# A joined-block solver and a state chain: other queues for loads and stores, weights one matrix per tile, norms in four parts

## What was changed

The first group's solved blocks are loaded half by SP and half by ScalarE, all later groups by SP alone; the solved blocks of the first half are stored by GpSimd as soon as they are solved, those of the second half by SP after the last load. The buffers `low` lie in two tensors (`XS0`, `QS0`) that exist until later, and the last two groups' stores are waited for in phase_d, ahead of the first inverse of the second half, and no longer at the end of phase_t. The experts' weights are loaded one matrix per tile from the fourth tile on. The norms of 22 tiles are worked out in four parts, in four steps of the chain instead of one.

```diff
@@ -359,10 +359,11 @@
         sem = lambda n: c.enter_context(nc.semaphore("t_" + n))
         own = sb("own", [P, room]); Tm = sb("Tm", [P, 2, C, H, C])
         later = [sb(f"later{i}", [P, 4, D]) for i in range(2)]; Tf = [sb(f"Tf{i}", [P, 2, 2, P]) for i in range(2)]
-        A = [sb(f"A{i}", [P, 4, 4, P]) for i in range(2)]; low = [sb(f"low{i}", [P, 4, D]) for i in range(2)]
+        A = [sb(f"A{i}", [P, 4, 4, P]) for i in range(2)]
+        low = [T[n][:].bitcast(F32).rearrange("p (c n) -> p c n", c=4) for n in ("XS0", "QS0")]; tail_stored = T["tail_stored"]
         psA = ps("psA", [P, 4, 512]); psB = [ps(f"psB{i}", [P, 2, D]) for i in range(2)]; psT = [ps(f"psT{i}", [P, 2, 2, P]) for i in range(2)]
         chain = sem("chain"); zeroed = sem("zeroed"); cleared = sem("cleared"); pchain = sem("pchain"); t_ready = sem("t_ready")
-        z_stored = sem("z_stored"); d_stored = sem("d_stored")
+        z_stored = sem("z_stored"); d_stored = sem("d_stored"); first_stored = sem("first_stored")
         l_loaded = [sem(f"l_loaded{i}") for i in range(2)]; turned = sem("turned"); turned_kept = sem("turned_kept")
         a_done = sem("a_done"); a_kept = sem("a_kept"); b_done = sem("b_done"); b_kept = sem("b_kept"); low_stored = [sem(f"low_stored{i}") for i in range(2)]
         block = c.enter_context(nc.Block())
@@ -374,11 +375,18 @@
 
         by_half = tn.rearrange("(x f t) (g n) -> f g x t n", f=2, t=C, g=2)
 
-        def load_group(eng_q, eng, m):
+        def store_solved(eng, hf, signal):
+            for b in range(B):
+                x0 = (b * L + hf * HALF) // WT
+                for f in range(2):
+                    eng.dma_start(by_half[f, f, x0:x0 + HALF // WT],
+                                  Tm[64 * b + f:64 * b + 64:2, hf].rearrange("p t h i -> p t (h i)")).then_inc(signal, 16)
+
+        def load_group(eng, m, c0, c1):
             hf, s = m // 4, m % 2
             if m >= 2:
-                eng_q.wait_ge(a_done, 8 * (m - 1))
-            for cc in range(4):
+                eng.wait_ge(a_done, 8 * (m - 1))
+            for cc in range(c0, c1):
                 x = 32 * (m % 4) + 8 * cc
                 eng.dma_start(later[s][:, cc], Tm[x:x + 8, hf].rearrange("x t h i -> x t (h i)")).then_inc(l_loaded[s], 16)
 
@@ -388,14 +396,10 @@
             sp.dma_start(by_half[1, 0], Tm[:, 1].rearrange("p t h i -> p t (h i)")).then_inc(z_stored, 16)
             for hf in range(2):
                 sp.wait_ge(t_ready, hf + 1)
-                load_group(sp, sp, 4 * hf + 1)
-                load_group(sp, sp, 4 * hf + 3)
-                for b in range(B):
-                    x0 = (b * L + hf * HALF) // WT
-                    for f in range(2):
-                        sp.dma_start(by_half[f, f, x0:x0 + HALF // WT],
-                                     Tm[64 * b + f:64 * b + 64:2, hf].rearrange("p t h i -> p t (h i)")).then_inc(d_stored, 16)
-            sp.wait_ge(d_stored, 16 * 8)
+                for k in range(4):
+                    load_group(sp, 4 * hf + k, 0, 2 if hf + k == 0 else 4)
+            store_solved(sp, 1, d_stored)
+            sp.wait_ge(d_stored, 16 * 4)
 
         @block.gpsimd
         def _(pool):
@@ -417,21 +421,15 @@
                 r0 = tile_of(m, 0) * P
                 dst = tn[r0:r0 + 4 * P].rearrange("(c r t) (g n) -> r g t c n", c=4, r=4, g=2)
                 for r in range(4):
-                    g_.dma_start(dst[r, 1, 0:C], low[m % 2][32 * r:32 * r + C]).then_inc(low_stored[m % 2], 16)
-
-            for hf in range(2):
-                pool.wait_ge(t_ready, hf + 1)
-                load_group(pool, g_, 4 * hf)
-                if hf == 1:
-                    store_low(2)
-                    store_low(3)
-                load_group(pool, g_, 4 * hf + 2)
-                store_low(4 * hf)
-                store_low(4 * hf + 1)
-            store_low(NM - 2)
-            store_low(NM - 1)
+                    g_.dma_start(dst[r, 1, 0:C], low[m % 2][32 * r:32 * r + C]).then_inc(low_stored[m % 2] if m < NM - 2 else tail_stored, 16)
+
+            pool.wait_ge(t_ready, 1)
+            store_solved(g_, 0, first_stored)
+            for m in range(NM):
+                store_low(m)
+            pool.wait_ge(first_stored, 16 * 4)
             for s in range(2):
-                pool.wait_ge(low_stored[s], NM // 2 * 64)
+                pool.wait_ge(low_stored[s], (NM // 2 - 1) * 64)
 
         @block.vector
         def _(dve):
@@ -500,6 +498,8 @@
                                         psA[:].rearrange("p r (f h t) -> p (r f) h t", f=4, t=C)[:, :, h], ACT.Copy, scale=mask[:, h, 0:1])
                 last.then_inc(a_kept, 1)
 
+            act.wait_ge(t_ready, 1)
+            load_group(a, 0, 2, 4)
             for u in range(NT // 2):
                 if u == NT // 4:
                     keep_low(u - 1)
@@ -570,38 +570,47 @@
 LATE = 5
 
 
-def roots(dve, ch, mean, var, ve, ti, tj, t, rs, nm):
+def first_guess(dve, ch, var, ve, ti, tj):
 
     ch.link(dve.tensor_scalar(ve, var, EPS, None, ALU.add))
     ch.link(dve.tensor_scalar(ti, ve.bitcast(I32), 1, None, ALU.arith_shift_right))
     ch.link(dve.tensor_scalar(tj, ti, -1.0, MAGIC, ALU.mult, ALU.add))
-    r = tj.bitcast(F32)
-    for step in range(3):
-        ch.link(dve.tensor_tensor(t, r, r, ALU.mult))
-        ch.link(dve.scalar_tensor_tensor(t, t, -0.5, ve, ALU.mult, ALU.mult))
-        ch.link(dve.scalar_tensor_tensor(rs, t, 1.5, r, ALU.add, ALU.mult))
-        r = rs
-    return dve.scalar_tensor_tensor(nm, mean, -1.0, rs, ALU.mult, ALU.mult)
-
-
-def roots2(nc, T, ch, lo, hi):
+
+
+def refine(dve, ch, ve, t, r, rs):
+
+    ch.link(dve.tensor_tensor(t, r, r, ALU.mult))
+    ch.link(dve.scalar_tensor_tensor(t, t, -0.5, ve, ALU.mult, ALU.mult))
+    ch.link(dve.scalar_tensor_tensor(rs, t, 1.5, r, ALU.add, ALU.mult))
+
+
+def roots2(nc, T, ch, lo, hi, parts=range(4)):
 
     part = lambda n: T[n][:].rearrange("p (b t) -> p b t", b=B)[:, :, lo:hi]
     m4 = T["mv2"][:].rearrange("p (b t) s -> p b t s", b=B)
-    return roots(nc.vector, ch, m4[:, :, lo:hi, 0], m4[:, :, lo:hi, 1], part("ve2"), part("ti2"), part("tj2"), part("tt2"), part("rs2"), part("nm2"))
-
-
-def load_experts(nc, sp, T, W):
+    if 0 in parts:
+        first_guess(nc.vector, ch, m4[:, :, lo:hi, 1], part("ve2"), part("ti2"), part("tj2"))
+    for k in range(3):
+        if k + 1 in parts:
+            refine(nc.vector, ch, part("ve2"), part("tt2"), part("tj2").bitcast(F32) if k == 0 else part("rs2"), part("rs2"))
+    if 3 in parts:
+        return nc.vector.scalar_tensor_tensor(part("nm2"), m4[:, :, lo:hi, 0], -1.0, part("rs2"), ALU.mult, ALU.mult)
+
+
+def load_expert(nc, sp, T, W, k):
 
     gw, wg, wu, wd, wv, wa, w_loaded, o_loaded = T["gw"], T["wg8"], T["wu8"], T["wd8"], T["wv"], T["wa"], T["w_loaded"], T["o_loaded"]
-    sp.dma_start(gw[:], W["gwT"].rearrange("(k p) e -> p k e", p=P)).then_inc(w_loaded, 16)
-    for k in range(KC):
+    if k < KC:
         sp.dma_start(wg[:, k], W["wgT"][k * P:(k + 1) * P]).then_inc(w_loaded, 16)
-        sp.dma_start(wu[:, k], W["wuT"][k * P:(k + 1) * P]).then_inc(w_loaded, 16)
-    sp.dma_start(wd[:], W["wdT"]).then_inc(w_loaded, 16)
-    sp.dma_start(wv[:], W["wvT"].rearrange("(k p) n -> p k n", p=P)).then_inc(o_loaded, 16)
-    sp.dma_start(wa[:], W["wa"].rearrange("(k p) n -> p k n", p=P)).then_inc(o_loaded, 16)
-    sp.dma_start(T["vbias"][:], W["wv_b"].to_broadcast([P, D])).then_inc(o_loaded, 16)
+    elif k < 2 * KC:
+        sp.dma_start(wu[:, k - KC], W["wuT"][(k - KC) * P:(k - KC + 1) * P]).then_inc(w_loaded, 16)
+    elif k == 2 * KC:
+        sp.dma_start(wd[:], W["wdT"]).then_inc(w_loaded, 16)
+    elif k == 2 * KC + 1:
+        sp.dma_start(gw[:], W["gwT"].rearrange("(k p) e -> p k e", p=P)).then_inc(w_loaded, 16)
+        sp.dma_start(wv[:], W["wvT"].rearrange("(k p) n -> p k n", p=P)).then_inc(o_loaded, 16)
+        sp.dma_start(wa[:], W["wa"].rearrange("(k p) n -> p k n", p=P)).then_inc(o_loaded, 16)
+        sp.dma_start(T["vbias"][:], W["wv_b"].to_broadcast([P, D])).then_inc(o_loaded, 16)
 
 
 def phase_d(nc, T, W, kv, tn, uu, kept):
@@ -763,7 +772,6 @@
                 load_inverse(i)
             sp.dma_start(gam[:], W["gamma"].to_broadcast([P, D])).then_inc(p_loaded, 16)
             load_rows(2)
-            load_experts(nc, sp, T, W)
             for i in range(NI):
                 if i >= 1:
                     sp.wait_ge(s_done, 4 * NS * i)
@@ -774,6 +782,8 @@
                 if i + 2 < NI:
                     for b in range(B):
                         sp.wait_ge(x_done[b], i + 1)
+                    if i + 2 == NI // 2:
+                        sp.wait_ge(T["tail_stored"], 128)
                     load_inverse(i + 2)
                 if i >= 1:
                     load_raw(sp, i - 1)
@@ -781,6 +791,8 @@
                     if i >= 3:
                         sp.wait_ge(y_ready, i - 2)
                     load_rows(i + 3)
+                if i >= 3:
```

(14 more changed lines are left out.)

## The computation

```python
def step(S, inp):                       # per head; S is 16 x 16
    k_t, v_t, q_t = inp
    S = lam * S
    u = beta * (v_t - jnp.einsum('kv,k->v', S, k_t))
    S = S + k_t[:, None] * u[None, :]
    o = jnp.einsum('kv,k->v', S, q_t)
    return (S, o)
...
x = x + _L0_attn_ref(_layernorm(x), W, ln_gamma, ln_beta, eta, lam_logit)
x = x + _L0_ffn_ref(_layernorm(x), gate_weight, bias, gate_proj, up_proj, down_proj)
x = x + _L1_attn_ref(_layernorm(x), w_att_val, wv_w, wv_b, out_w, out_b)
x = x + _L1_ffn_ref(_layernorm(x), w_gate, w_up, w_down)
```

## Where the time went without the edit

| | us |
|---|---|
| median of three runs | 2682.32 (2681.38 to 2683.3) |
| profiled execution, its own time | 2682.88 |
| its span in the profile | 2680.8 |
| PE busy | 2415.7 (90%) |
| DVE busy | 1985.5 (74%) |
| ACT busy | 1445.2 (54%) |
| POOL busy | 361.0 (13%) |
| joined blocks, first transposition to last store issued | 187 to 265 |
| state chain (phase_d) begins | 272 |

### Profiler output for the unedited kernel

How to read it: one execution, slowest core, us unless ns; L and a number is a source line. 1 busy time by engine, 2 the same in 40 slices (tenths; PEclk the granted TensorE clock), 3 DMA queues, 4 the chain that set the end, 5 groups by cost and what they waited for, 6 DMA issues and landing times. The chain is left out here.

```text
span 2680.8 us, 50904 instructions
## 1 busy us (share of the span) xinstructions
PE 2415.7 (90%) x17672; PEld 1120.8 (42%) x17672; DVE 1985.5 (74%) x3851; ACT 1445.2 (54%) x1859; POOL 361.0 (13%) x716
## 2 busy tenths in 40 slices
PE   4616688899999889999999999999999999997988
PEld 4515566566666423333323323323323323332777
DVE  8494244566556589998989989989989989981555
ACT  4413244423333226666666666666666666666443
POOL 2413255412122360000000000000000000000000
PEclk9758799899999969999999999999999999999999
DMA  4536666101211230101010010101001010100000
GB/s 135 122 60 136 192 170 166 39 1 52 67 40 52 91 100 17 33 17 33 17 33 17 21 29 17 33 17 33 17 17 33 17 33 17 33 5 1 16 24 24
DMA packets 125279, 132.43 MB, mean 49 GB/s; under 512 B 28272, under 2 KB 100336, under 8 KB 124912
## 3 DMA queue, kind: packets, MB, share of 16 engines
q1 hardware_dynamic: 122736, 124.97, 17.0%
q0 software_dynamic: 2304, 4.21, 1.0%
HBM read 74.17 MB, written 46.14 MB: 45 GB/s over the span
## 5 line engine op out<-in xcount | busy, mean ns | idle before, releaser
L1625 ACT ACTIVATE e_Pt<-e_psS 128x1024 f32<-128x1024 f32 x1024 | 993.0, 1021 | 492.7 <-PE e_psS L1659 489.5
L1521 DVE TENSOR_REDUCE e_mx<-e_psM 128x1 f32<-128x512 f32 x1024 | 658.8, 686 | 59.1 <-PE e_psM L1650 55.8
L1521 DVE TENSOR_REDUCE mx<-e_psM 128x1 f32<-128x512 f32 x984 | 633.1, 686 | 78.7 <-PE e_psM L1650 75.4
L1670 PE MATMUL e_psO<-e_Pt,e_Vh 128*32 128x512 f32 x4096 | 548.8, 608 | 0.7 <-ACT e_Pt L1625 0.7
L1650 PE MATMUL e_psM<-e_XS,e_QS 96*128 96x512 bf16 x1536 | 533.1, 387 | 5.8 <-DVE e_mx L1521 5.1
L1659 PE MATMUL e_psS<-e_QS,e_XS 128*128 128x512 bf16 x1536 | 458.9, 381 | 17.1 <-issue 15.0
L1650 PEld LDWEIGHTS e_psM<-e_XS,e_QS 96*128 96x128 bf16 x1536 | 148.6, 97 | 478.6 <-DVE e_mx L1521 227.0
L1659 PEld LDWEIGHTS e_psS<-e_QS,e_XS 128*128 128x128 bf16 x1536 | 147.8, 98 | 170.5 <-ACT e_Pt L1625 23.8
L1599 POOL TENSOR_TENSOR e_M<-e_mneg,e_one 128x16 bf16<-128x16 f32 x32 | 7.1, 221 | 1367.6 <-DVE e_mneg L1526 1367.5
L1272 ACT ACTIVATE m_sg<-m_psG 128x512 f32<-128x512 f32 x64 | 38.2, 597 | 254.9 <-PE m_psG L1332 254.9
L1670 PEld LDWEIGHTS e_psO<-e_Pt,e_Vh 128*32 128x32 f32 x4096 | 81.1, 108 | 215.9 <-issue 214.3
(11 more groups left out here) (252 smaller groups left out, 2549.3 us busy)
## 6 DMA issues: line engine op xcount, KB each, us to landing
e_QS<-qp SPq DMA_DIRECT2D x144, 64.0 KB, 2.5
e_XS<-xp SPq DMA_DIRECT2D x144, 64.0 KB, 2.5
kv<-a_vs SPq DMA_DIRECT2D x8, 1024.0 KB, 8.8
d_kn<-kv SPq DMA_DIRECT2D x32, 256.0 KB, 3.1
d_kg<-kv SPq DMA_DIRECT2D x64, 128.0 KB, 3.0
d_tbd<-tn SPq DMA_DIRECT2D x128, 64.0 KB, 2.0
vx<-m_vst SPq DMA_DIRECT2D x8, 1024.0 KB, 6.3
e_Vh<-vx SPq DMA_DIRECT2D x32, 256.0 KB, 2.6
```

The lines of the kernel that those rows point to most:

```text
L1521: v.reduce_max(mx[r % 2][:, t, q:q + 1], psM[place(t * NQC + q) % MB][:], AX.X).then_inc(max_used, 1)
L1625: a.activation(Pt[kt % 2][:, half * 2 * QC:(half + 1) * 2 * QC], psS[half][:].rearrange("p a c -> p (a c)"), ACT.Exp, scale=float(d) ** -0 ...
L1670: last = t_.matmul(psO[32 * j:32 * j + 32], Vh[r % 2][:, kt], Pt[kt % 2][:, j * QC:(j + 1) * QC], start=(kt == 0), stop=(kt == KT - 1))
```

## Measured

Run time went down by 0.54%.

The changed kernel takes 2666.94 us (median of 5 runs, 2660.85 to 2670.56), the kernel before 2681.38 us (2680.27 to 2683.3): a ratio of 0.9946, 95% interval [0.9925, 0.9968], so 14.4 us less. The same kernel measured again took 2667.32 us against 2682.41 us, ratio 0.9947 [0.9928, 0.9966].

The account below looks back on a forecast made before the run. Two stretches each end with a wait that TensorE has nothing to hide behind, so time saved reaches the end. Joined blocks 3 + seam 4 + chain 11 + norms 2 = 20 us, from 2682.3 to 2662, range 2652 to 2673.

Parts of the forecast that it names:

- The experts' weights: State chain: the 7.9 us wait for the third tile's inverse goes, the granted clock holds (3 us): 11 us gained.
- the chain's slack: State chain: single weight loads issued later fit into it; no separate size given.
- The way to the other side: SP issues too late: six later groups cost 3 us each, inverses in five steps 4 each; 2700 us; slower 0.03.
- The first group's load: Joined blocks: two loads each on SP and ScalarE land in about 8 us, not 13; 4 of 5 us counted.
- 3 us lost for later groups: Joined blocks: SP loads every group, so one or two more groups make TensorE wait 2.31 us each; 3 us lost.
- the second half no longer starts beside stores: Joined blocks: the second half's start is no longer shared with the first half's stores; 2 us gained.
- The seam: Last stores to next stage's first load: 6.3 us after the issue ends becomes 2 to 3 us; 4 us gained.
- The norms: State chain: in one piece they delayed the state once by up to 2.8 us; in parts they hide; 2 us gained.

## Review

### Why the prediction was right, and where it was wrong

The forecast was 2662 us, 20 us less than before, in a range of 2652 to 2673; the time is 2667, 14.4 us less, and 15.1 less when measured again. The direction, the main cause and the range hold, and the gain was put too high.

**The experts' weights are the main cause.** They were 3.5 MB of loads that SP issued in one burst ahead of the state chain, just before the loads that the chain needs next. With only this part of the change in the kernel before, it took 2669.1 us instead of 2682.4; with only this part undone in the changed kernel, 2681.3 instead of 2667.3. The prediction expected 11 us: 7.9 us of waiting for the third tile's inverse and 3 us of lower clock behind it. The profiles show 10.5 us between the chain's first and ninth step (36 us to 25), with the wait down to 0.5 us and the granted clock at 1.00 from 300 to 330 us, where before it was 0.77, behind the wait. The prediction put the wait down to the DMA engines alone, which were full while the weights came in. The rows show a second way: SP issued the third tile's inverses 23.0 us after the chain's first load and now issues them after 14.5 us, and such a load lands in a median of 4.1 us where it took 5.8. The late issue is the larger part of the two by these rows, but no run separates them. The prediction also said that single weight loads later would fit the chain's slack. They do: from the ninth step to the last, where these loads now run, the changed kernel takes 173.5 us, and 173.4 with the weights back in front; with the weights moved and nothing else changed it is 178.9 us against 177.7 and 177.8, some 1 us more. The way to the other side that it named, inverses late in five steps, did not come about: one wait of 0.5 us is left.

**The first group's load is the step that failed.** The prediction had it land in about 8 us by two queues, even beside GpSimd's 2 MB of stores, and counted 4 us. It took 17.5 us, in place of 13.3. With the stores held back until the loads had landed it took 8.8 us, so the size was right for loads with no stores beside them and the word "even" was wrong. What stands in the Trainium skill, "DMA: Bandwidth & Descriptors", section "Queues, rings and completion order", agrees with this: each DMA engine takes turns between the queues that have work for it, so on an engine that carries both, the loads share its time with the stores. Two other entries of that sum repaired a part of it. The prediction took 3 us lost for later groups, now that SP loads them all; those waits did not grow but fell, from 4.3 us to 2.1 (2.3 to 4.3 us in four profiles with the old loads, 1.8 to 2.3 in three with the new). And the second half no longer starts beside stores: from the last transposition of the first half to the first of the second half there are 6.3 us, where there were 8.0 to 9.6, about the 2 us that were forecast; the wait of 1.70 us for the second half's first group, which counts among the 4.3 us, is a part of these. From the end of solving to the last product of the joined blocks there are 86.6 us on average in the three profiles with the new loads and stores, against 87.4 in the four with the old ones: 0.8 us where 3 were forecast, less than the 2.7 us by which that stretch scatters.

**The seam**, where the stores' landing is no longer waited for, gives 2.7 us: from 9.5 to 6.8 between the last joining product and the chain's first load, in every profile alike. The prediction took 4, as it expected 2 to 3 us to be left after the last issue; 3.5 us are.

**The norms** give more than the 2 us forecast. In one piece they held VectorE until TensorE waited 2.79 us, and the prediction priced only that wait. The steps behind it then ran at the lower clock, the next two in 3.9 and 4.7 us in place of 3.1. From the ninth step to the last the chain takes 173.2 to 173.5 us with the norms in parts, in four of five profiles (177.1 in the fifth, which has a standstill of 1.91 us), and 177.7 to 178.9 in one piece. In the kernel before with this part alone it is 173.2 against 177.8: 4.6 us, of which 1.1 is given back as the last part ends later, 3.5 in all. With this part alone the kernel took 2677.9 us instead of 2683.1 (interval of the gain 1.6 to 6.4).

**The sum** of what the profiles show is 0.8 + 2.7 + 10.5 + 3.5 = 17.5 us; the runs show 14.4 and 15.1, with intervals of 9 to 20 us. The totals agree within what was measured, the shares do not. By runs the weights alone bring 13.3 us and the norms alone about 4, and all but the weights only about 1 (with the weights back the kernel took 0.9997 [0.9988, 1.0007] of the time before, which is at most 3.2 us less), where the profiles give 0.8 + 2.7 + 3.5 = 7.0 us to the same parts. So what the seam and the joined blocks are worth at the end is not shown by any run, and no kernel with one of them alone was measured. The stages behind the change scatter between 2172.6 and 2178.3 us from profile to profile, more than the parts are worth. Whether they hide a small cost of the change, or only scatter, stays open.

### What to carry to other kernels

Loads that nobody needs soon should not be issued ahead of loads that a serial chain needs next, even where issuing them early seems free: here 3.5 MB in one burst cost about 13 us, and spread one matrix per tile at most some 1 us in the chain and, perhaps, standstills of 0.3 to 2 us. Such a burst costs twice: it delays the issue of what stands behind it in the same program, and it fills the DMA engines. A transfer moved to another queue is still priced with everything that runs on the same DMA engines in the same microseconds; if stores and loads meet, moving the stores moves the wait. And a short wait in front of TensorE costs more than its length when the clock falls behind it, so look at the steps that follow before sizing it.

### What the runs showed of the hardware

- Behind a wait of 7 to 9 us in a chain of small products the granted clock fell to the lower of its levels (1.2 of 2.4 GHz): the product of 1.16 us took 2.08. A wait of 2.79 us and standstills of 1.91 and 1.42 us within a step were also followed by slower steps (up to 4.7, 4.1 and 4.1 us, instead of 3.1). Behind a standstill of 1.97 us in another profile the granted clock stayed at 1.00, so the length alone does not decide.
- A VectorE instruction on 128x22 numbers, where the ones behind it take 0.18 us, took 1.13 us while GpSimd was in an addition of 128x512 (1.29 us), and the next one 0.99 us beside a GpSimd instruction of 1.05 us. The Trainium skill, "SBUF — State Buffer", section "SBUF: two separate sides", says that GpSimd shares a pair of ports with such VectorE instructions as run in a two-port mode or read two inputs from SBUF, as an exclusive lock that whoever starts first holds for the whole instruction. The rows agree with such a lock: the first small instruction starts at 486.27, inside GpSimd's 486.07 to 487.36, and ends at 487.40; the second starts at 487.43, inside GpSimd's 487.33 to 488.38, and ends at 488.42. In which mode the first one ran, no row shows.
- TensorE stood still in the state chain with nothing that the profile shows to wait for: 0.31 us in one profile of the changed kernel and up to 1.91 us in the other, 1.97 us in the kernel before with only the weights moved, 1.42 us in the changed kernel with GpSimd's first stores held back. The four profiles of kernels with the weights in one burst have none of 0.3 us or more. Their length differs between two executions of one kernel; whether the weight loads bring them about is open.
- The end of the first solving lay between 168.1 and 175.5 us over eight profiles, though the work ahead of it is the same in all these kernels.
